# Re-laying VectorE's and TensorE's steps in the gates phase of a graph layer with routed experts, on one core

## The chip, the cores and the metric

The kernel runs on one core of one Trainium2 chip. The metric is the device time of that core in microseconds (us), from the first to the last instruction of one execution with what lies around it. A core has five engines that run their own instruction queues and wait for each other by semaphores: TensorE (PE: matmuls and transposes), VectorE (DVE), ScalarE (ACT), GpSimd (POOL) and SyncE (SP, which here only issues DMAs).

## The reference

128 graphs of 128 nodes with 128 features pass a gated graph layer, then a layer of eight experts of which each node uses two.

```python
x = x + gnn(layernorm(x), adj, ...)          # ends in a gated unit:
    # r = sigmoid(gi_r + gh_r); z = sigmoid(gi_z + gh_z)
    # n = tanh(gi_n + r * gh_n); return (1 - z) * n + z * x
x = x + ffn(layernorm(x), router_w, w1, w2, w3)
    logits = flat @ router_w.T
    probs = softmax(logits)
    topk_probs, topk_idx = top_k(probs, 2)
    topk_probs = topk_probs / (sum(topk_probs) + 1e-09)
    ...                                      # out = sum of gate * expert(x) over the two
```

## The kernel before

The program has phases: weights, "states" (layer norm, messages, the spectra of the convolution), the convolution in the frequency domain, "gates", and the experts' tiles. The gates phase handles 32 groups of four graphs (GB = 4, so 512 columns). It is a software pipeline written out by hand: `gates_body(st)` is written once for each engine, and `st.has(-k)` marks the steps that a turn g of the loop does for group g-k. Each engine runs its own copy of the loop in its own order, and named semaphores tie them (`after` waits; `after_apart` waits in an instruction apart). Turns 8 to 27 are a hardware loop of four turns unrolled; the turns before and behind it are written out with constant counts, and their waits need no register work.

For a group the steps go through the engines like this (lines of the kernel before):

- turn g (step 0): PE transforms the convolution back (L1530 to L1533, `conv2_ps`), DVE forms `ysum` (L1201), ACT makes `y` and its half-precision part `yh` (L970, L972), DVE the rest `yl` (L1229), PE the products of `yh` and `yl` (second use of L1515 to L1517, `gates_ps`). Before them PE makes 18 products of the state (first use of the same lines); the last three of them wait for `npre` of the group before.
- turn g+1 (step -1): ACT `rt`, `zt` (L961, L963), DVE `rhn`, `npre` (L1192, L1195), ACT `nn` (L966), POOL `dxn` (L855), DVE `zd`, `gru` (L1233, L1236), PE transposes `gru` (L1570).
- turn g+2 (step -2): DVE adds the input (`rows[..X2]`, L1187). This rewrites a buffer of four in turn, so it waits on `scattered[l]`: the four scatter DMAs of group g-4, which POOL issued one turn earlier, must have landed. Then DVE's statistics (L1043, L1047), and POOL the reciprocal root: `varpb` and the power (L864, L866, `ln2_power`).
- turn g+3 (step -3): DVE `nbias` (L1179), which waits for that power, ACT the normalized `xn2` (L983), PE transposes it (L1559), ACT `xn2T` (L994), PE the router's logits (L1576); POOL `xn2l` (L860).
- turn g+4 (step -4): DVE the eight largest of each logit row (L1216), `lshift` (L1218), their indices (L1220), `picks` (L1223); ACT `lexp` (L975); DVE the softmax sum and the gate weights (L1239 to L1245); PE the `rank` (L1550 to L1553); DVE the slots (L1258 to L1266).
- turn g+5 (step -5): POOL scatters the group's rows by four indirect DMAs (L848), two ahead of `dxn` and two behind it.

SP issues for each turn the loads of `y` and `x`, then, after `dxn`, the load of the saved states (768 KB), and two transposing loads of expert weights.

The lines that set the order on DVE at the start of a turn:

```python
if st.has(-3):
    after_apart(dve, ln2_power, g(-3) + 1)
    dve.scalar_tensor_tensor(out=nbias[p], ...).then_inc(ln2_rstd, 1)
if st.has(-2):
    after(dve, gruT_ps, g(-2) + 1)
    after(dve, scattered[l], st.turn(-2, LANES) * GB * 16)
```

Of the kernel before, what the change touches and what calls it, by code (L numbers as in the profile page):

```python
# [8 lines left out]
I32 = mybir.dt.int32  # L9
# [4 lines left out]
P = 128  # L14
GB = 4
# [66 lines left out]
def build(nc, x, adj, w_se, b_se, conv1_w, bn1_g, bn1_b, bn1_m, bn1_v, conv2_w, bn2_g, bn2_b, bn2_m, bn2_v,  # L82
# [25 lines left out]
    with ExitStack() as ctx:  # L108
# [3 lines left out]
        def sem(name):  # L112
            return ctx.enter_context(nc.semaphore(name))
# [49 lines left out]
        SHIFT_STEP = 7  # L163
        PICK_STEPS = 7
        SLOT_STEPS = 4

# [110 lines left out]
        lshift, lexp = [small() for _ in range(2)]  # L277
        topi = carve(GB * NE).bitcast(mybir.dt.uint32).rearrange("p (b e) -> p b e", b=GB)
        prob = small(GB * TOPK)
        CLASSES = TOPK * NE  # L280
# [610 lines left out]
        def _(act):  # L891
# [64 lines left out]
            def gates_body(st):  # L956
# [69 lines left out]
        def _(dve):  # L1026
# [147 lines left out]
            def gates_body(st):  # L1174
                g = st.g
                if st.has(-3):
                    p = st.side(-3)
                    after_apart(dve, ln2_power, g(-3) + 1)
                    dve.scalar_tensor_tensor(out=nbias[p], in0=mvb[p][:, :, 0], scalar=-1.0, in1=rstdb[p], op0=ALU.mult, op1=ALU.mult).then_inc(ln2_rstd, 1)  # L1179
                if st.has(-2):  # L1180
# [15 lines left out]
                if st.has(0):  # L1196
# [5 lines left out]
                                             op0=ALU.mult, op1=ALU.add).then_inc(ysum_ready, 1)  # L1202

                n = [0]

                def step(ins):
                    n[0] += 1
                    ins.then_inc(pick_step, 1)
                    after_apart(dve, pick_step, g(-4) * PICK_STEPS + n[0])

                if st.has(-4):
                    p = st.side(-4)
# [8 lines left out]
                    step(ins)  # L1221
# [4 lines left out]
                if st.has(0):  # L1226
                    after(dve, yh_ready, g(0) + 1)
                    after(dve, gates_ps, g(-1) + 1)
                    dve.tensor_tensor(yl, y, yh, ALU.subtract).then_inc(yl_ready, 1)  # L1229
                if st.has(-1):  # L1230
                    after(dve, dxn_ready, g(-1) + 1)
                    after(dve, zt_ready, g(-1) + 1)
                    dve.scalar_tensor_tensor(out=zd, in0=zt, scalar=1.0, in1=dxn, op0=ALU.add, op1=ALU.mult).then_inc(zd_ready, 1)  # L1233
                    after(dve, zd_ready, g(-1) + 1)
                    after(dve, gruT_ps, g(-2) + 1)
                    dve.scalar_tensor_tensor(out=gru, in0=zd, scalar=0.5, in1=nn, op0=ALU.mult, op1=ALU.add).then_inc(gru_ready, 1)  # L1236
                if st.has(-4):
                    dve.wait_ge(lexp_ready, g(-4) + 1)
                    step(dve.tensor_reduce(lsum, lexp, AX.X, ALU.add))  # L1239
                    step(dve.reciprocal(lrec, lsum))  # L1240
                    step(dve.tensor_tensor(prob, lexp[:, :, 0:TOPK], lrec.unsqueeze(2).to_broadcast([P, GB, TOPK]), ALU.mult))  # L1241
                    step(dve.scalar_tensor_tensor(out=den, in0=prob[:, :, 0], scalar=1e-9, in1=prob[:, :, 1], op0=ALU.add, op1=ALU.add))
                    step(dve.reciprocal(dinv, den))
                    for k, at in enumerate((G1, G2)):
                        dve.scalar_tensor_tensor(out=rows[st.lane(-4, LANES)][:, :, at], in0=prob[:, :, k], scalar=1.0 / WS,  # L1245
                                                 in1=dinv, op0=ALU.mult, op1=ALU.mult)
                    assert n[0] == PICK_STEPS, n[0]
                if st.has(-4):
                    p = st.side(-4)
                    n2 = [0]  # L1250

                    def place(ins):
                        n2[0] += 1
                        ins.then_inc(slot_step, 1)
                        return g(-4) * SLOT_STEPS + n2[0]

                    after(dve, rank_ps, g(-4) + 1)
                    n_rank = place(dve.tensor_tensor(rank_of, picks[p], rank, ALU.mult))  # L1258
                    n_sum = place(dve.tensor_reduce(pickedsum, picks[p].rearrange("p b k e -> p k e b"), AX.X, ALU.add))
                    dve.wait_ge(slot_step, n_rank)  # L1260
                    n_slot = place(dve.tensor_reduce(slotf, rank_of, AX.X, ALU.add))
                    dve.wait_ge(slot_step, n_sum)
                    place(dve.tensor_tensor(carry[:, :, :], carry[:, :, :], pickedsum, ALU.add))
                    dve.wait_ge(slot_step, n_slot)
                    dve.tensor_copy(rows[st.lane(-4, LANES)][:, :, D1].bitcast(I32), slotf[:, :, 1])
                    dve.tensor_copy(slot[st.lane(-4, LANES)], slotf[:, :, 0]).then_inc(slots_ready, 1)  # L1266
                    assert n2[0] == SLOT_STEPS
                if st.has(-2):
                    l, p = st.lane(-2, LANES), st.side(-2)
                    r = rows[l]  # L1270
                    ids = r[:, :, D2].bitcast(I32)
                    dve.tensor_scalar(ids, ids, float(LANES * W), None, ALU.add)
# [95 lines left out]
        def _(pe):  # L1368
# [152 lines left out]
            def gates_body(st):  # L1521
                g = st.g
                if st.has(0):
# [4 lines left out]
                    for b in range(GB):  # L1528
# [15 lines left out]
                    after(pe, npre_ready, g(0))  # L1544
                    product(bank[3][:, :], 2 * 3 + 1, mh, ml, True, False)
                if st.has(-4):
                    after(pe, picks_ready, g(-4) + 1)
# [7 lines left out]
                if st.has(-3):  # L1555
# [4 lines left out]
                    ins.then_inc(xn2T_ps, 1)  # L1560
                if st.has(0):
                    after(pe, yl_ready, g(0) + 1)
                    for gate, o in ((0, 1), (1, 2), (2, 3)):
                        ins = product(bank[o][:, :], gate * 3, yh, yl, False, True)
                    ins.then_inc(gates_ps, 1)
                if st.has(-1):
# [4 lines left out]
                    ins.then_inc(gruT_ps, 1)  # L1571
                if st.has(-3):
                    after(pe, xn2T_ready, g(-3) + 1)
                    after(pe, slots_ready, g(-4) + 1)
                    for b in range(GB):
                        ins = pe.matmul(bank[7][:, b * NE:(b + 1) * NE], xn2T[:, b * P:(b + 1) * P], routerT[:, :], start=True, stop=True)  # L1576
                    ins.then_inc(logits_ps, 1)

# [102 lines left out]
```

## Time and profile before

| | before |
|---|---|
| median of 3 runs | 1306.95 us (1306.33 to 1311.88) |
| profiled execution | 1306.68 us, span 1304.6 us |
| turns 4 to 7 of the gates phase (span 386.16 to 436.75) | 50.59 us |
| turns 8 to 27 (436.75 to 705.90) | 269.15 us |
| turns 28 to 31 (705.90 to 757.90) | 52.00 us |

A turn is counted from one start of L1187 on DVE to the next. The span is what the profiler saw from the first to the last instruction; the device time has about 2 us around it. Busy time of TensorE is no measure of its work alone, as its matmuls overlap.

### The profile page before, as it was taken

How to read it: one execution, taken by the hardware profiler on the slowest of the kernel's cores; microseconds unless marked ns; L12 is line 12 of the kernel's file. 1: busy time of each engine (PE TensorE's matmuls, PEld its weight loads, DVE VectorE, ACT ScalarE, POOL GpSimd, SP SyncE). 2: the span in 40 equal slices, each digit the busy share in tenths (PEclk: the TensorE clock that was granted, in tenths of full speed). 3: DMA queues.
4: the chain of work that ended last, by engine and by line, in shares of the span. 5: the costliest groups of instructions: out<-in, count | busy, mean ns of one | idle time of the engine just before them, and what ended most of it. 6: DMA issues, size and time to landing. Idle time of an engine off the chain costs nothing.

```text
span 1304.6 us, 36771 instructions
## 1 busy us (share of the span) xinstructions
PE 1108.7 (85%) x9490; PEld 815.4 (62%) x9491; DVE 972.2 (75%) x3436; ACT 736.2 (56%) x1688; POOL 671.9 (52%) x761
## 2 busy tenths in 40 slices
PE   4999999889798888888878842999999849999994
PEld 2777777648554444444444431788888748888884
DVE  4688888585368877777777872788888838888884
ACT  2788887783255544545455440566666526666663
POOL 4245454106225656556565662466666626666664
PEclk9999999999899888889988865999999979999997
DMA  6966666445656555545555115997887745555451
GB/s 167 259 199 217 194 222 192 160 95 160 215 143 162 156 163 149 166 138 158 148 154 151 60 50 154 212 218 202 218 216 200 176 79 121 125 131 125 116 139 50
DMA packets 288539, 207.54 MB, mean 159 GB/s; under 512 B 149959, under 2 KB 265138, under 8 KB 288466
## 3 DMA queue, kind: packets, MB, share of 16 engines
q1 hardware_dynamic: 270962, 161.52, 47.4%
q0 software_dynamic: 17504, 45.13, 11.0%
q8 instruction: 36, 0.59, 0.2%
q14 instruction: 37, 0.30, 0.1%
HBM read 94.56 MB, written 88.67 MB: 140 GB/s over the span
## 4 chain that ended last, share of the span: by engine, by line
PE 47%; DVE 22%; issue 14%; POOL 7%; SPq 4%; ACT 2%; DMA 2%; DVEq 1%; POOLq 0%; ACTq 0%
PE bank L1617 7%; PE bank L1619 6%; PE bank L1618 6%; PE bank L1632 3%; PE bank L1631 3%; PE bank L1633 3%; POOL spare L866 3%; PE bank L1448 2%; POOL out_dram L882 2%; DVE spare L1043 2%; DVE work L1233 2%; DVE work L1192 2%; PE bank L1416 2%; DVE spare L1241 2%; PE bank L1435 2%
## 5 line engine op out<-in xcount | busy, mean ns | idle before, releaser
L1002 ACT ACTIVATE slots<-bank 128x256 f32<-128x256 f32 x426 | 162.9, 382 | 213.1 <-PE bank L1619 203.8
L1617 PE MATMUL bank<-slots,spectral 128*128 128x256 f16 x852 | 236.1, 277 | 45.9 <-DMA slots<-routed 21.7
L1322 DVE SCALAR_TENSOR_TENSOR slots<-bank,slots 128x256 f32<-128x256 f32 x426 | 179.4, 421 | 110.9 <-ACT slots L1002 109.2
L1618 PE MATMUL bank<-slots,spectral 128*128 128x256 f16 x852 | 235.0, 276 | 0.0
L1619 PE MATMUL bank<-slots,work 128*128 128x256 f16 x852 | 234.9, 276 | 0.0
L882 POOL DMA_INDIRECT joined<-work,slots x142 | 140.4, 989 | 114.0 <-issue 63.9
L882 POOL DMA_INDIRECT out_dram<-work,slots x142 | 141.4, 996 | 106.6 <-issue 58.7
L1328 DVE TENSOR_TENSOR slots<-slots 128x256 f16<-128x256 f32 x426 | 177.5, 417 | 2.3 <-issue 2.3
L1007 ACT ACTIVATE slots<-slots 128x256 f16<-128x256 f32 x426 | 174.1, 409 | 2.8 <-DVE slots L1322 2.8
L1631 PE MATMUL bank<-spectral,slots 128*128 x852 | 152.2, 219 | 4.3 <-DVE work L1343 4.2
L1633 PE MATMUL bank<-spectral,slots 128*128 x852 | 150.9, 219 | 2.0 <-issue 2.0
L1632 PE MATMUL bank<-work,slots 128*128 x852 | 151.1, 220 | 1.0 <-issue 1.0
L848 POOL DMA_INDIRECT routed<-work,spare x128 | 130.6, 1020 | 32.8 <-issue 32.5
L1617 PEld LDWEIGHTS bank<-slots,spectral 128*128 x852 | 83.6, 98 | 71.7 <-issue 54.9
L966 ACT ACTIVATE work<-work,coef 128x512 f32<-128x512 f32 x32 | 23.1, 722 | 148.6 <-DVE work L1195 148.6
L1619 PEld LDWEIGHTS bank<-slots,work 128*128 x852 | 84.3, 99 | 11.5 <-issue 0.3
L1631 PEld LDWEIGHTS bank<-spectral,slots 128*128 128x128 f16 x852 | 83.3, 98 | 9.7 <-issue 8.2
L1618 PEld LDWEIGHTS bank<-slots,spectral 128*128 x852 | 84.4, 99 | 7.2
L1343 DVE SCALAR_TENSOR_TENSOR work<-bank,work 128x128 f32<-128x128 f32 x284 | 86.0, 346 | 0.8 <-PE bank L1633 0.8
L1633 PEld LDWEIGHTS bank<-spectral,slots 128*128 128x128 f16 x852 | 83.4, 98 | 3.3 <-issue 3.3
L1515 PE MATMUL bank<-slots,gwh 128*128 128x512 f16 x192 | 85.0, 443 | 0.0
L1632 PEld LDWEIGHTS bank<-work,slots 128*128 128x128 f16 x852 | 83.2, 98 | 2.7
(258 smaller groups left out, 2898.3 us busy)
## 6 DMA issues: line engine op xcount, KB each, us to landing
saved_states<-slots SPq DMA_DIRECT2D x32, 768.0 KB, 4.7
slots<-saved_states SPq DMA_DIRECT2D x32, 768.0 KB, 4.6
work<-routed SPq DMA_DIRECT2D x71, 260.0 KB
xring<-in_x_dram SPq DMA_DIRECT2D x64, 256.0 KB, 3.1
work<-joined SPq DMA_DIRECT2D x71, 130.0 KB
conv_spectrum<-xring SPq DMA_DIRECT2D x33, 256.0 KB, 2.3
work<-in_adj_dram SPq DMA_DIRECT2D x32, 256.0 KB, 3.6
work<-conv_spectrum SPq DMA_DIRECT2D x32, 256.0 KB
```

The costliest lines, as they stand in the source:

```text
L848: pool.indirect_dma_start(routed, bass.IndirectOffsetOnAxis(ap=slot[p][:, b:b + 1], axis=0), rows[p][:, b, 0:ROW], None).then_inc(scattere ...
L882: pool.indirect_dma_start(to, bass.IndirectOffsetOnAxis(ap=dest[d][:, b:b + 1], axis=0), tile[l][:, b, X2:X2 + width], None).then_inc(lane ...
L1002: act.activation(act1[c], h1_of(st, 0, c), ACT.Silu, scale=1.0 / WS).then_inc(act1_ready, 1)
L1007: act.activation(hidh[st.side(off)][c], hid[c], ACT.Copy).then_inc(hidh_ready, 1)
L1322: dve.scalar_tensor_tensor(out=hid[c], in0=h3_of(st, off, c), scalar=1.0 / WS, in1=act1[c], op0=ALU.mult, op1=ALU.mult).then_inc(hid_ready, 1)
L1328: dve.tensor_tensor(hidl[s][c], hid[c], hidh[s][c], ALU.subtract).then_inc(hidl_ready, 1)
L1617: pe.matmul(o, hi[:, at], xh, start=True, stop=False)
L1618: pe.matmul(o, hi[:, at], xl, start=False, stop=False)
L1619: ins = pe.matmul(o, lo[:, at], xh, start=False, stop=True)
L1631: pe.matmul(o, hidh[s][c][:, cols], w2h[:, at], start=c == 0 and b == 0, stop=False)
L1632: pe.matmul(o, hidh[s][c][:, cols], w2l[:, at], start=False, stop=False)
L1633: ins = pe.matmul(o, hidl[s][c][:, cols], w2h[:, at], start=False, stop=c == EC - 1 and b == GT - 1)
```

## The change

Six things are changed, all in the gates phase:

1. DVE: `nbias` (step -3) no longer opens the turn; it stands behind `ysum`.
2. DVE: `lshift`, which subtracted the maximum from all eight values of each row, is gone. A `tensor_scalar` negates the maxima (`negmax`, 128x4), and ACT takes the exponential of the unshifted values with that as its bias, one activation for each of the four graphs instead of one for all.
3. DVE: the gate weights are e_k / (e_1 + e_2 + 1e-9 * sum), without dividing by the sum first: one reciprocal and the product `prob` are gone, one small addition is new.
4. DVE: the small dependent steps are set between large ones (`yl` before `picks`, the sum before `zd`, and so on), and the slots' steps are mixed with the weights' steps.
5. PE: the three `yh`/`yl` product groups stand ahead of `rank` and of the `xn2` transposes.
6. PE: the logits are no longer the last step of a turn but stand behind the back transform of the next turn.

```diff
@@ scalar
+                    after(act, slots_ready, g(-5) + 1)
+                    for b in range(GB):
+                        ins = act.activation(lexp[:, b, :], top[:, b, :], ACT.Exp, bias=negmax[:, b:b + 1])
+                    ins.then_inc(lexp_ready, 1)
-                    act.activation(lexp, lshift, ACT.Exp).then_inc(lexp_ready, 1)
@@ vector, the new order from ysum on
+                if st.has(-3):
+                    after_apart(dve, ln2_power, g(-3) + 1)
+                    dve.scalar_tensor_tensor(out=nbias[p], ...).then_inc(ln2_rstd, 1)
                 if st.has(-4):
                     for b in range(GB):
                         ins = dve.max(top[:, b, :], logits[:, b, :])
-                    step(ins)
-                    dve.tensor_tensor(lshift, top, top[:, :, 0:1].to_broadcast([P, GB, NE]), ALU.subtract).then_inc(lshift_ready, 1)
+                    maxima = mark(ins)
+                    after_apart(dve, pick_step, maxima)
+                    dve.tensor_scalar(negmax, top[:, :, 0], -1.0, None, ALU.mult).then_inc(lshift_ready, 1)
...
-                    step(dve.reciprocal(lrec, lsum))
-                    step(dve.tensor_tensor(prob, lexp[:, :, 0:TOPK], lrec.unsqueeze(2).to_broadcast([P, GB, TOPK]), ALU.mult))
-                    step(dve.scalar_tensor_tensor(out=den, in0=prob[:, :, 0], scalar=1e-9, in1=prob[:, :, 1], op0=ALU.add, op1=ALU.add))
-                    step(dve.reciprocal(dinv, den))
+                    second_added = mark(dve.scalar_tensor_tensor(out=den, in0=lsum, scalar=1e-9, in1=lexp[:, :, 1], op0=ALU.mult, op1=ALU.add))
...
+                    both_added = mark(dve.scalar_tensor_tensor(out=lrec, in0=den, scalar=1.0, in1=lexp[:, :, 0], op0=ALU.mult, op1=ALU.add))
...
+                    inverted = mark(dve.reciprocal(dinv, lrec))
@@ tensor
+                if st.has(-4):
+                    after(pe, xn2T_ready, g(-4) + 1)
+                    for b in range(GB):
+                        ins = pe.matmul(bank[7][:, b * NE:(b + 1) * NE], xn2T[:, b * P:(b + 1) * P], routerT[:, :], start=True, stop=True)
```

How the instructions then stand. First DVE, in the hardware loop, from the statistics of one turn to `picks` of the next; before (spare holds the small tiles, work the large ones, bank is the accumulator memory):

```order
L1047 BN_AGGR spare<-spare 128x2 x3
L1179 SCALAR_TENSOR_TENSOR spare<-spare 128x4 [waits ln2_power]
L1187 TENSOR_TENSOR work<-bank,xring 128x4x128 [waits scattered3,x_landed3,gruT_ps]
L1192 SCALAR_TENSOR_TENSOR work<-work 128x512 [waits npre_ready,rt_ready,hn_ready]
L1195 SCALAR_TENSOR_TENSOR work<-bank,work 128x512 [waits nn_ready,rhn_ready]
L408 REGISTER_ALU
L1201 SCALAR_TENSOR_TENSOR work<-bank,coef,slots 128x512 [waits yh_ready,states_landed1,conv2_ps]
L1216 MAX spare<-bank 128x8 [waits logits_ps]
L1216 MAX spare<-bank 128x8 x3
L408 ISA
L1218 TENSOR_TENSOR spare<-spare 128x32 [waits pick_step]
```

and of the changed kernel at the same place:

```order
L1199 SCALAR_TENSOR_TENSOR work<-bank,work 128x512 [waits nn_ready,rhn_ready]
L406 REGISTER_ALU
L1205 SCALAR_TENSOR_TENSOR work<-bank,coef,slots 128x512 [waits yh_ready,states_landed1,conv2_ps]
L1210 SCALAR_TENSOR_TENSOR spare<-spare 128x4 [waits ln2_power]
L1215 MAX spare<-bank 128x8 [waits logits_ps]
L1215 MAX spare<-bank 128x8 x3
L406 ISA
L1218 TENSOR_SCALAR spare<-spare 128x4 [waits pick_step]
L1220 MAX_INDEX spare<-spare,bank 128x8 x4
L1225 TENSOR_TENSOR work<-work 128x512 [waits gates_ps,yh_ready]
L406 REGISTER_ALU
L1230 TENSOR_TENSOR spare<-enum,spare 128x4x8 [waits pick_step]
```

The wait for `ln2_power` moved from ahead of the four large operations to behind them, and `yl` (L1229 before, L1225 now) from behind `picks` to ahead of it.

Then PE, from the last state product of a turn to the next turn's; before:

```order
L1517 MATMUL bank<-slots,gwl 128x512
L1550 MATMUL bank<-spare,tri 128x64 [waits slots_ready,picks_ready]
...
L1559 MATMUL bank<-ident,work 128x128 [waits xn2T_ready,xn2_ready]
L1559 MATMUL bank<-ident,work 128x128 x3
L1515 MATMUL bank<-work,gwh 128x512 [waits yl_ready]
...
L1570 MATMUL bank<-ident,work 128x128 [waits x2_ready,gru_ready]
L1570 MATMUL bank<-ident,work 128x128 x3
L1576 MATMUL bank<-routerT,spare 128x8 [waits slots_ready,xn2T_ready]
L1576 MATMUL bank<-routerT,spare 128x8 x3
L1530 MATMUL bank<-table,work 128x128 [waits ysum_ready,y_landed1]
```

and of the changed kernel, from the first product of `yh`:

```order
L1515 MATMUL bank<-work,gwh 128x512 [waits yl_ready]
...
L1562 MATMUL bank<-spare,tri 128x64 [waits slots_ready,picks_ready]
...
L1571 MATMUL bank<-ident,work 128x128 [waits xn2T_ready,xn2_ready]
L1571 MATMUL bank<-ident,work 128x128 x3
L1577 MATMUL bank<-ident,work 128x128 [waits x2_ready,gru_ready]
L1577 MATMUL bank<-ident,work 128x128 x3
L1530 MATMUL bank<-table,work 128x128 [waits ysum_ready,y_landed1]
...
L1539 MATMUL bank<-routerT,spare 128x8 [waits slots_ready,xn2T_ready]
L1539 MATMUL bank<-routerT,spare 128x8 x3
```

`rank` now waits in the queue behind nine products, and the logits stand behind the 16 matmuls of the back transform. POOL's and SP's own instructions and their order are the same.

## Rows read from the trace of the kernel before

**Rows 1.** Windows: length, busy PE, PEld, DVE, ACT, POOL, clock, DMA share, GB/s.
```profile
386.16:436.75 50.59, 43.30 (x277) 24.10 (x277) 43.01 (x182) 26.59 (x53) 27.21 (x29) 0.97 0.60 154
436.75:705.90 269.15, 224.84 (x1279) 119.14 (x1277) 206.54 (x900) 132.48 (x260) 155.58 (x160) 0.89 0.54 153
705.90:757.90 52.00, 45.15 (x241) 23.43 (x240) 42.76 (x182) 26.50 (x52) 30.75 (x32) 0.85 0.24 79
605.50:608.50 3.00, 3.00 (x9) 1.09 (x8) 2.25 (x13) 0.72 (x2) 1.15 (x1) 0.50 1.01 313
```

**Rows 2.** DVE's waits, 400 to 760: us in total, times, longest.
```profile
DVE spare L1179 <- POOL spare L866: 46.3, 27, 1.8
DVE work L1233 <- issue: 1.9, 1, 1.9
```

**Rows 3.** Timeline of DVE, one turn: start, us, instruction.
```profile
598.55 0.69 DVE L1187 TENSOR_TENSOR work<-bank,xring 128x512 f32<-128x512 f32 x1 [0.16 <-issue]
601.68 1.12 DVE L1218 TENSOR_TENSOR spare<-spare 128x32 f32<-128x32 f32 x1 [0.15 <-DVE spare L1216]
...
605.68 0.18 DVE L1239 TENSOR_REDUCE spare<-spare 128x4 f32<-128x32 f32 x1
606.01 0.18 DVE L1240 RECIPROCAL spare<-spare 128x4 f32<-128x4 f32 x1 [0.15 <-DVE spare L1239]
606.34 0.66 DVE L1241 TENSOR_TENSOR spare<-spare 128x8 f32<-128x8 f32 x1 [0.15 <-DVE spare L1240]
...
607.79 0.24 DVE L1245 SCALAR_TENSOR_TENSOR work<-spare 128x4 f32<-128x4 f32 x2
...
608.48 0.17 DVE L1265 CAST work<-spare 128x4 int32<-128x4 f32 x1
608.56 0.16 DVE L1266 CAST spare<-spare 128x4 int32<-128x4 f32 x1
...
609.71 0.38 DVE L1047 BATCH_NORM_AGGREGATE spare<-spare 128x2 f32<-128x6 f32 x4
```

**Rows 4.** Timeline of POOL, the same turn.
```profile
597.04 1.04 POOL L866 TENSOR_TENSOR spare<-spare,half 128x4 f32<-128x4 f32 x1 [0.18 <-POOL spare L864]
...
599.71 0.97 POOL L848 DMA_INDIRECT routed<-work,spare  x1 [0.30 <-issue]
601.50 1.26 POOL L855 TENSOR_TENSOR work<-slots,work 128x512 f32<-128x512 f32 x1 [0.82 <-ACT work L966]
...
604.21 1.06 POOL L848 DMA_INDIRECT routed<-work,spare  x1 [0.30 <-issue]
605.83 1.15 POOL L860 TENSOR_TENSOR work<-work 128x512 f16<-128x512 f32 x1 [0.56 <-ACT work L991]
...
610.71 1.04 POOL L866 TENSOR_TENSOR spare<-spare,half 128x4 f32<-128x4 f32 x1 [0.18 <-POOL spare L864]
```

**Rows 5.** L848's DMAs: the one issued at 604.21, then 769.8 to 793.7.
```profile
DMA to landing us min/median/max: 4.9/4.9/4.9
DMA to landing us min/median/max: 2.4/2.6/5.5
```

**Rows 6.** Timeline of PE, the same turn.
```profile
601.05 0.38 PE L1515 MATMUL bank<-slots,gwh 128*128 128x512 f16 x1
601.26 0.38 PE L1516 MATMUL bank<-slots,gwh 128*128 128x512 f16 x1
...
603.96 0.20 PE L1550 MATMUL bank<-spare,tri 128*128 128x64 f16 x1 [2.10 <-DVE spare L1223]
...
606.20 0.63 PE L1515 MATMUL bank<-work,gwh 128*128 128x512 f16 x1
```

**Rows 7.** Timeline of DVE in turn 32, POOL's xn2l from 764.91.
```profile
760.25 0.19 DVE L1218 TENSOR_TENSOR spare<-spare 128x32 f32<-128x32 f32 x1
...
764.44 1.74 DVE L1245 SCALAR_TENSOR_TENSOR work<-spare 128x4 f32<-128x4 f32 x2
```

**Rows 8.** Timeline of ACT, the turn of rows 3.
```profile
602.84 0.23 ACT L975 ACTIVATE spare<-spare 128x32 f32<-128x32 f32 x1 [0.24 <-DVE spare L1218]
```

More of the change, by code:

```diff
@@ L163, in build @@
         SHIFT_STEP = 7
-        PICK_STEPS = 7
-        SLOT_STEPS = 4
+        PICK_STEPS = 10
         def carver(space):
@@ L276, in build @@
         top = small()
-        lshift, lexp = [small() for _ in range(2)]
+        lexp = small()
         topi = carve(GB * NE).bitcast(mybir.dt.uint32).rearrange("p (b e) -> p b e", b=GB)
-        prob = small(GB * TOPK)
+        negmax = carve(GB)
         CLASSES = TOPK * NE
@@ L385, in build @@
         pick_step = sem("pick_step")
-        slot_step = sem("slot_step")
         scattered = [sem(f"scattered{i}") for i in range(LANES)]
@@ L1175, in gates_body, with mark @@
                 g = st.g
[L1176 to L1179, printed above, removed]
+                marks = [0]
+                def mark(ins):
+                    marks[0] += 1
+                    ins.then_inc(pick_step, 1)
+                    return g(-4) * PICK_STEPS + marks[0]
                 if st.has(-2):
@@ L1216, in gates_body @@
                         ins = dve.max(top[:, b, :], logits[:, b, :])
-                    step(ins)
-                    dve.tensor_tensor(lshift, top, top[:, :, 0:1].to_broadcast([P, GB, NE]), ALU.subtract).then_inc(lshift_ready, 1)
+                    maxima = mark(ins)
+                    after_apart(dve, pick_step, maxima)
+                    dve.tensor_scalar(negmax, top[:, :, 0], -1.0, None, ALU.mult).then_inc(lshift_ready, 1)
                     for b in range(GB):
                         ins = dve.max_index(topi[:, b, :], top[:, b, :], logits[:, b, :])
-                    step(ins)
+                    indices = mark(ins)
+                if st.has(0):
+                    after(dve, yh_ready, g(0) + 1)
+                    after(dve, gates_ps, g(-1) + 1)
+                    dve.tensor_tensor(yl, y, yh, ALU.subtract).then_inc(yl_ready, 1)
+                if st.has(-4):
+                    p = st.side(-4)
+                    after_apart(dve, pick_step, indices)
                     for k in range(TOPK):
@@ L1225, in gates_body @@
                     ins.then_inc(picks_ready, 1)
[L1226 to L1229, printed above, removed]
+                    after_apart(dve, lexp_ready, g(-4) + 1)
+                    summed = mark(dve.tensor_reduce(lsum, lexp, AX.X, ALU.add))
                 if st.has(-1):
@@ L1244, in gates_body @@
-                    for k, at in enumerate((G1, G2)):
-                        dve.scalar_tensor_tensor(out=rows[st.lane(-4, LANES)][:, :, at], in0=prob[:, :, k], scalar=1.0 / WS,
-                                                 in1=dinv, op0=ALU.mult, op1=ALU.mult)
-                    assert n[0] == PICK_STEPS, n[0]
-                if st.has(-4):
[L1249 to L1264, printed above, removed]
@@ new lines, in gates_body @@
+                    p, r = st.side(-4), rows[st.lane(-4, LANES)]
+                    after_apart(dve, pick_step, second_added)
+                    both_added = mark(dve.scalar_tensor_tensor(out=lrec, in0=den, scalar=1.0, in1=lexp[:, :, 0], op0=ALU.mult, op1=ALU.add))
+                    after_apart(dve, picks_ready, g(-4) + 1)
+                    counted = mark(dve.tensor_reduce(pickedsum, picks[p].rearrange("p b k e -> p k e b"), AX.X, ALU.add))
+                    after_apart(dve, pick_step, both_added)
@@ new lines, in gates_body @@
+                    inverted = mark(dve.reciprocal(dinv, lrec))
+                    after(dve, rank_ps, g(-4) + 1)
+                    placed = mark(dve.tensor_tensor(rank_of, picks[p], rank, ALU.mult))
+                    after_apart(dve, pick_step, inverted)
+                    for k, at in enumerate((G1, G2)):
+                        dve.scalar_tensor_tensor(out=r[:, :, at], in0=lexp[:, :, k], scalar=1.0 / WS, in1=dinv, op0=ALU.mult, op1=ALU.mult)
+                    mark(dve.tensor_tensor(carry[:, :, :], carry[:, :, :], pickedsum, ALU.add))
@@ L1265, in gates_body @@
+                    after_apart(dve, pick_step, placed)
+                    found = mark(dve.tensor_reduce(slotf, rank_of, AX.X, ALU.add))
+                    assert marks[0] == PICK_STEPS, marks[0]
+                if st.has(-2):
+                    ids = rows[st.lane(-2, LANES)][:, :, D2].bitcast(I32)
+                    dve.tensor_scalar(ids, ids, float(LANES * W), None, ALU.add)
+                if st.has(-4):
+                    after_apart(dve, pick_step, found)
                     dve.tensor_copy(rows[st.lane(-4, LANES)][:, :, D1].bitcast(I32), slotf[:, :, 1])
@@ L1534, in gates_body @@
                     ins.then_inc(conv2_ps, 1)
+                if st.has(-4):
+                    after(pe, xn2T_ready, g(-4) + 1)
+                    after(pe, slots_ready, g(-5) + 1)
+                    for b in range(GB):
+                        ins = pe.matmul(bank[7][:, b * NE:(b + 1) * NE], xn2T[:, b * P:(b + 1) * P], routerT[:, :], start=True, stop=True)
+                    ins.then_inc(logits_ps, 1)
+                if st.has(0):
                     after(pe, states_landed[l], (st.turn(0, LANES) + 1) * 16)
@@ L1545, in gates_body @@
                     product(bank[3][:, :], 2 * 3 + 1, mh, ml, True, False)
+                if st.has(0):
+                    after(pe, yl_ready, g(0) + 1)
+                    for gate, o in ((0, 1), (1, 2), (2, 3)):
+                        ins = product(bank[o][:, :], gate * 3, yh, yl, False, True)
+                    ins.then_inc(gates_ps, 1)
                 if st.has(-4):
@@ L1560, in gates_body @@
                     ins.then_inc(xn2T_ps, 1)
[L1561 to L1565, printed above, removed]
                 if st.has(-1):
@@ L1571, in gates_body @@
                     ins.then_inc(gruT_ps, 1)
[L1572 to L1577, printed above, removed]
             gates_loop(pe, gates_body, 0)
```

16 lines of the change are left out of this document (5 added, 11 removed).

## Prediction

> **What bounds the kernel now.** I read the busy shares by window first, then who waits for whom, then one turn of the loop on each engine. In the 20 turns of the hardware loop a turn takes 269.15 / 20 = 13.46 us, and no engine is full: VectorE (DVE) is busy 206.54 of 269.15 us, TensorE (PE) 224.84 [rows 1]. But DVE has one large wait, `nbias` for GpSimd's (POOL's) power, 46.3 us in 27 turns, 1.8 us in a turn of the loop [rows 2]. The rest of DVE's turn is one unbroken row: from `x2` at 598.55 to the end of the last L1047 at 609.71 + 0.38 = 610.09 it is 11.54 us, with no wait longer than 0.16 [rows 3]. So the turn is a circle: DVE's statistics end, POOL's power ends 0.62 + 1.04 = 1.66 us later (610.71 in [rows 4] against 610.09), `nbias`, then DVE's 11.5 us again. PE waits for DVE (2.10 us for `picks`) and so does everything else [rows 6]. Outside the loop the turns cost 50.59 / 4 = 12.6 us (turns 4 to 7) and 13.0 us (28 to 31) [rows 1].
>
> **Part 1, `nbias` moved.** Its wait goes if the power ends before DVE has done four large operations. The power ends 1.66 us after the statistics; `x2` to the start of L1218 is 601.68 - 598.55 = 3.13 us, of which the four large ones are about 2.6. Hidden, with 0.9 to spare. ScalarE (ACT) gets `nbias` 2.8 us later in the turn, but it is busy 6.6 us of 13.46 [rows 1], and `xn2` stands there behind `yh` anyway: price nothing, up to 1 us if ACT had no room.
>
> **Parts 2 to 4, DVE's own row.** L1218 took 1.12 us in the loop and 0.19 in turn 32 [rows 3, 7]. The difference is POOL: `dxn` runs from 601.50 to 602.76 and L1218, started at 601.68, ends with it at 602.80 [rows 3, 4]. L1241 (0.66) ends at 607.00, and POOL's `xn2l` at 606.98. Without such a meeting `negmax` costs about 0.2: -0.86. The chain L1239 to L1245 is 607.79 - 605.68 = 2.11 us: each dependent step starts 0.33 after the one before it (605.68, 606.01, 606.34), where independent small ones start 0.08 apart (608.48, 608.56) [rows 3]. Four steps remain of five, each behind something else; I take 0.14 each, 0.56: -1.55. `picks` behind `yl` saves its gap of 0.15, `nbias` comes into the row with 0.2. DVE's row without any wait: 11.54 - 0.86 - 1.55 - 0.15 + 0.2 = 9.2 us. Four exponentials of a quarter of the row cost ACT at most 4 x 0.23 instead of 0.23 [rows 8], 0.7 more, in front of `xn2`; that lies in ACT's idle half, and DVE asks for `lexp` after 1.3 us of other work. If that cover were gone, 0.7.
>
> **What the meetings with POOL cost.** DVE operations with both inputs in SBUF stood still while a POOL tensor operation ran (above, and L1245 with 1.74 us for two small steps while `xn2l` ran from 764.91 [rows 7]). In the new order `rhn` comes 0.6 us after `x2`, where the power may now run; `yl` and `picks` meet `dxn`; weights and `carry` may meet `xn2l`. POOL's three operations are 1.04 + 1.26 + 1.15 = 3.45 us [rows 4], so the cost is 0 to 3.45 a turn. Before, 0.9 + 0.45 was paid on two of three. I take 1.4, as much as then: DVE's row S = 10.6.
> The Trainium skill, GPSIMD Engine Reference, section Key points, says that POOL's SBUF interfaces are shared, with contention for DVE instructions in a 2-port mode or with two SBUF inputs. The trace agrees for two SBUF inputs (1.12 us against 0.19). By that rule `negmax` could be held as well as `lshift` was; then its 0.86 us is not saved, and the total would also be 12 higher.
> A second rule speaks against part 4: VectorE: DVE Perf Modes, section Rules for kernel authors, says that the pipe is drained between chained operations regardless, so that only the number of operations counts. The trace shows otherwise here (0.33 apart when dependent, 0.08 when not). By the rule some 0.9 us of my saving on the row would not come, and as half of it shows in T (below), the total would be 28 x 0.45 = 12 higher, 1257.
>
> **Which wait is next.** Not DVE's row but its first wait, `scattered`. `x2` of turn g+1 rewrites the rows that POOL scattered in turn g. Before, the fourth scatter was issued at 604.21 and landed 4.9 us later [rows 5], at 609.1; `x2` came 2.9 us behind it, at 612.0. Now the same path: from the end of the statistics 1.66 to the end of the power; two scatters to 600.68, that is 2.60 from the power's end at 598.08 (0.15 to the next operation); `dxn` 1.26; so 5.67. The fourth scatter starts 604.21 - 602.76 = 1.45 later, and lands 4.9 later: 12.0 us. The statistics are those of turn g-1, the `x2` that of turn g+1, two turns from `x2` of g-1, which is S before them: 2T = S + 12.0 = 22.6, T = 11.3 us for a turn of the loop. DVE's row alone would allow 10.6. The landing is bounded by 2.6 (the end, where no state is loaded) and by about 5.5 [rows 5].
>
> **Part 5 and 6, PE.** At full clock products start 0.21 to 0.22 apart, at half clock twice that [rows 6]; PE's busy time is 224.84 / 20 = 11.24 us a turn, of which 3.0 at half clock (below) did 1.5 us of work: 9.7 at full clock, an estimate from these. Before, PE stands still 2.10 us for `picks`, and from 605.5 to 608.5 the clock is 0.50, which is 1.2 GHz [rows 1]; the loop's mean of 0.89 says 0.22 x 13.46 = 3.0 us in each turn. With the nine `yh` products directly behind the state products, PE waits some 1.5 us for `yl` and little else. I expect the full clock. `rank` now comes 1.95 + 0.4 us behind `yl`, at 8.2 us in the turn; DVE reaches `rank_of` at about 8: 0.2 at most, inside the 1.4. The logits behind the back transform are done 2 us ahead of `max`: nothing.
>
> **The sum.** Loop: 20 x (13.46 - 11.3) = 43.2. Turns 4 to 7, where waits need no register work and both S and POOL's path are shorter (12.6 before, 0.85 less than in the loop; I take 0.4): T = 10.9, 50.59 - 43.6 = 7.0. Turns 28 to 31: two at 10.9, two at 10.0 (no state load, so landings of 2.6 and DVE's row decides), and a stall of 1.8 with no releaser before L1233 that I leave in [rows 2]: 52.00 - 43.6 = 8.4. Turns 2, 3 and 32 to 35: 3. Together 61.6 from the profiled 1306.68: 1245.1. The median is 0.3 higher; I say 1245.
>
> **The rivals.**
> A, the forecast (scatter landing sets the turn): 0.45.
> B, scatters land sooner, or POOL's queue runs further ahead: T = 10.3 in the loop, 9.8 outside. 20 x 3.15 + 11 + 11 + 3 = 88: 1219. For it the 2.6 us at the end, against it 4.9 in the loop. 0.22.
> C, PE keeps its stretch at half clock: the nine products take 3.8 us instead of 1.95, `rank` comes 1.9 later, S = 12.5, T = 12.2 in the loop, 11.7 outside: 20 x 1.25 + 3.7 + 3.7 + 2 = 34: 1272. For it that PE still idles 1.5 us and then has light work (`rank`, transposes). 0.18.
> D, DVE is held at all three of POOL's operations, as the skill's rule allows: S = 9.2 + 3.45, or 12.9 with `negmax` held, T = 12.5: about 27 off, 1280. 0.08.
> E, slower: PE falls to half clock and stays there; 9.7 becomes 19 us, T = 19, 1306.7 + 20 x 5.5 + 8 x 6.2 = 1466. It decides from 7.6 us of half clock in a turn on (9.7 + 3.8 > 13.5), where 3.0 are seen. 0.04.
> F, the change does nothing: the power's wait follows `nbias` to its new place. POOL would have to end it 1 us later than it does, queued behind `xn2l`. 0.03.
>
> **Range and chances.** 1216 to 1280 takes in A, B, C and most of D. Beyond about 0.5% a measurement of this kernel tells a change from none. Faster 0.93, same 0.03, slower 0.04.
>
> **What would show it.** In the profile of the changed kernel: no wait of `nbias` for POOL; a new wait of `x2`, about 0.7 us a turn, put down to a DMA or to issue; DVE's reductions and reciprocal without gaps; PE's clock near 1.0 in the loop; starts of `x2` 11.3 apart. Wrong if `x2` never waits (B), if the clock's mean stays near 0.89 (C), or if `rhn`, `yl` or `negmax` take over 1.2 us in most turns (D).

## The result and the profile after

The changed kernel takes 1275.05 us (median of 4 runs, 1271.41 to 1277.59) against 1306.64 of the kernel before beside it: a ratio of 0.975, 95% interval 0.971 to 0.979. That is 31.6 us less; I had forecast 61.6 less, 1245. The profiled execution of the changed kernel has a span of 1273.9 us.

Windows of the changed kernel over turns 8 to 27, 4 to 7 and 28 to 31 (each from one start of `x2` to another; columns as in [rows 1]: length, busy PE, PEld, DVE, ACT, POOL, clock, DMA share, GB/s):

```profile
433.48:676.58 243.10, 212.85 (x1277) 116.76 (x1276) 217.06 (x881) 143.91 (x320) 164.90 (x159) 0.92 0.59 169
383.99:433.48 49.49, 44.72 (x290) 25.21 (x288) 40.03 (x177) 30.09 (x67) 30.46 (x30) 0.97 0.66 167
676.58:724.84 48.26, 39.68 (x237) 21.87 (x235) 40.61 (x176) 28.67 (x64) 32.95 (x31) 0.93 0.24 80
```

Against [rows 1] the loop gained 26.1 us (13.46 to 12.16 us a turn), turns 4 to 7 gained 1.1 and turns 28 to 31 gained 3.7: 30.9 in all, against a span that is 30.7 shorter. DVE has fewer instructions in the loop (881 instead of 900) and is busy longer (217.06 instead of 206.54 us). That is the first thing to see: some of its instructions take longer than they take when they run undisturbed.

DVE's waits in the loop of the changed kernel:

```profile
DVE work L1191 <- DMA routed<-work,spare: 10.9, 11, 2.2
DVE spare L1255 <- PE bank L1565: 7.5, 10, 2.3
DVE spare L1218 <- DVE spare L1215: 3.1, 20, 0.2
```

The wait of `nbias` for the power of [rows 2] is gone. Two new ones are there: `x2` (L1191 now) for the scatter's landing, and `rank_of` (L1255 now) for `rank`.

Two turns in DVE's timeline of the changed kernel (start, us, instruction, wait before it):

```profile
579.92 0.69 DVE L1191 TENSOR_TENSOR work<-bank,xring 128x512 f32<-128x512 f32 x1 [0.98 <-DMA routed<-work,spare]
...
583.13 1.64 DVE L1218 TENSOR_SCALAR spare<-spare 128x4 f32<-128x4 f32 x1 [0.16 <-DVE spare L1215]
...
585.27 0.67 DVE L1225 TENSOR_TENSOR work<-work 128x512 f16<-128x512 f32 x1
...
587.78 0.18 DVE L1253 RECIPROCAL spare<-spare 128x4 f32<-128x4 f32 x1
588.26 0.22 DVE L1255 TENSOR_TENSOR spare<-spare,bank 128x64 f32<-128x64 f16 x1 [0.30 <-PE bank L1565]
588.47 1.21 DVE L1258 SCALAR_TENSOR_TENSOR work<-spare 128x4 f32<-128x4 f32 x2
...
591.23 0.38 DVE L1048 BATCH_NORM_AGGREGATE spare<-spare 128x2 f32<-128x6 f32 x4
591.52 0.66 DVE L1191 TENSOR_TENSOR work<-bank,xring 128x512 f32<-128x512 f32 x1
...
596.17 1.53 DVE L1230 TENSOR_TENSOR spare<-enum,spare 128x32 f16<-128x32 f32 x2
...
599.70 1.59 DVE L1258 SCALAR_TENSOR_TENSOR work<-spare 128x4 f32<-128x4 f32 x2
...
602.83 0.38 DVE L1048 BATCH_NORM_AGGREGATE spare<-spare 128x2 f32<-128x6 f32 x4
604.02 0.69 DVE L1191 TENSOR_TENSOR work<-bank,xring 128x512 f32<-128x512 f32 x1 [0.81 <-DMA routed<-work,spare]
```

and POOL's, over the same stretch:

```profile
583.46 1.28 POOL L853 TENSOR_TENSOR work<-slots,work 128x512 f32<-128x512 f32 x1
...
588.48 1.17 POOL L858 TENSOR_TENSOR work<-work 128x512 f16<-128x512 f32 x1 [0.80 <-ACT work L992]
...
592.22 1.46 POOL L864 TENSOR_TENSOR spare<-spare,half 128x4 f32<-128x4 f32 x1 [0.18 <-POOL spare L862]
...
596.26 1.27 POOL L853 TENSOR_TENSOR work<-slots,work 128x512 f32<-128x512 f32 x1
...
599.00 0.99 POOL L846 DMA_INDIRECT routed<-work,spare  x1 [0.30 <-issue]
600.02 1.16 POOL L858 TENSOR_TENSOR work<-work 128x512 f16<-128x512 f32 x1
```

Read them side by side. `negmax`, four elements a partition, takes 1.64 us and ends at 584.77, when `dxn` (583.46 + 1.28 = 584.74) ends. In the next turn `negmax` gets by and the two `picks` take 1.53, to 597.70, over `dxn`'s end at 597.53. The two weight steps take 1.21 and 1.59 us beside `xn2l` (0.24 when undisturbed). The turns alternate: 11.60 us with no wait at its end, then 12.50 with one of 0.81 for the fourth scatter, issued at 599.00 and needed at 604.02, 5.0 us later. PE's clock is at half (1.2 GHz) in eight stretches of the loop, 3.5 to 7.5 us long, and at full in the rest. The first line below lies in the last but one of these stretches; the second covers 74 us without any, in which the turns still alternate between 11.6 and 12.5 to 12.75 us:

```profile
579.20:584.30 5.10, 5.10 (x14) 1.79 (x15) 4.19 (x10) 1.99 (x3) 4.37 (x5) 0.50 0.47 153
585.00:659.00 74.00, 60.51 (x391) 33.27 (x390) 67.40 (x274) 44.54 (x102) 50.98 (x50) 1.00 0.59 168
```

### The profile page after: what moved, and what is told of

Its sections match the earlier page's. It is cut to its first block, busy times and chain, and to the rows that moved or that the text cites. A ratio compares the mean times of both kernels' runs of the same rounds, so it can differ in the third digit from the quotient of the medians.

```text
span 1273.9 us, 36886 instructions
## 1 busy us (share of the span) xinstructions
PE 1094.5 (86%) x9490; PEld 814.0 (64%) x9491; DVE 975.3 (77%) x3404; ACT 755.4 (59%) x1784; POOL 688.1 (54%) x761
## 4 chain that ended last, share of the span: by engine, by line
PE 57%; issue 12%; DVE 10%; DMA 7%; POOL 7%; SPq 4%; ACT 2%; DVEq 0%; POOLq 0%; ACTq 0%
PE bank L1618 7%; PE bank L1620 6%; PE bank L1619 6%; DMA routed<-work,spare 4%; PE bank L1633 3%; PE bank L1632 3%; PE bank L1634 3%; PE bank L1448 3%; PE bank L1515 3%; POOL routed L846 2%; PE bank L1516 2%; PE bank L1517 2%; PE bank L1435 2%; PE bank L1431 2%; PE bank L1416 2%
## 5 line engine op out<-in xcount | busy, mean ns | idle before, releaser
L846 POOL DMA_INDIRECT routed<-work,spare x128 | 140.7, 1099 | 33.0 <-issue 32.8
L1515 PE MATMUL bank<-slots,gwh 128*128 128x512 f16 x192 | 78.2, 407 | 2.3 <-DVE work L1199 2.3
```

Source lines behind the costliest of these rows:

```text
L846: pool.indirect_dma_start(routed, bass.IndirectOffsetOnAxis(ap=slot[p][:, b:b + 1], axis=0), rows[p][:, b, 0:ROW], None).then_inc(scattere ...
```

## The experiments

Below, a **hold** is what a DVE instruction takes beyond its bare duration: its mean in the loop less the bare one (0.17 us for 128x4, 0.19 for 128x32, 0.69 for 128x512, as these forms take elsewhere), times its count, over 20 turns. For the changed kernel: `negmax` 0.93 - 0.17 = 0.76, `picks` 2 x (0.49 - 0.19) = 0.61, weights 2 x (0.66 - 0.17) = 0.99, together 2.4 us a turn. The table gives the turns 8 to 27 of every kernel's profiled execution, in us a turn; "own" is what is left of the turn, small waits for other things included. "Power", "landing" and `rank` are the waits of `nbias` for POOL's power, of `x2` for a scatter's landing and of `rank_of` for `rank`. Each ratio is to runs of the kernel before taken beside that kernel, with medians of 1305.8 to 1307.2.

| kernel | median us | ratio to before (95%) | turn | holds | power | landing | `rank` | own |
|---|---|---|---|---|---|---|---|---|
| before | 1306.6 | | 13.46 | 1.34 | 1.8 | 0 | 0 | 10.3 |
| algebra_only | 1299.9 | 0.994 to 0.997 | 13.14 | 1.35 | 1.8 | 0 | 0 | 10.0 |
| nbias_only | 1291.7 | 0.985 to 0.990 | 13.00 | 2.49 | 0 | 0.2 | 0 | 10.3 |
| nbias_back | 1308.4 | 1.000 to 1.002 | 13.66 | 0.88 | 1.8 | 0 | 1.9 | 9.1 |
| nbias_pe_back | 1281.3 | 0.978 to 0.983 | 12.47 | 1.79 | 1.8 | 0.05 | 0 | 8.8 |
| changed kernel | 1275.1 | 0.971 to 0.979 | 12.16 | 2.37 | 0 | 0.55 | 0.4 | 8.8 |
| x2_late | 1279.6 | 0.974 to 0.981 | 12.22 | 2.14 | 0 | 0 | 0.85 | 9.2 |
| pe_back | 1271.8 | 0.971 to 0.976 | 12.05 | 2.31 | 0 | 0.65 | 0 | 9.1 |
| pe_x2late | 1274.0 | 0.974 to 0.978 | 12.06 | 2.76 | 0 | 0.05 | 0 | 9.2 |
| pe_xn2l | 1265.8 | 0.967 to 0.973 | 12.13 | 1.10 | 0 | 0.95 | 0 | 10.1 |
| pe_dxn | 1253.5 | 0.955 to 0.961 | 11.82 | 1.18 | 0 | 0.85 | 0 | 9.8 |
| pe_both_late | 1228.1 | 0.936 to 0.942 | 10.63 | 0 | 0 | 0.3 | 0 | 10.3 |
| both_late | 1226.5 | 0.937 to 0.941 | 10.64 | 0.05 | 0 | 0.4 | 0 | 10.2 |

The last four carry 0.6 (one operation) or 1.2 us (two) of POOL's former work in "own"; less that, "own" is 8.8 to 9.5 in every kernel with the re-laid steps and 10.0 to 10.3 in the three without. The 9.5 (pe_xn2l) has 0.4 of waiting for the `gru` transposes in it.

**nbias_only**: the first part of the change alone, on the kernel before.

```diff
-                if st.has(-3):                      # first in the turn
-                    after_apart(dve, ln2_power, g(-3) + 1)
-                    dve.scalar_tensor_tensor(out=nbias[p], ...)
...
                     dve.scalar_tensor_tensor(out=ysum, ...)
+                if st.has(-3):
+                    after_apart(dve, ln2_power, g(-3) + 1)
+                    dve.scalar_tensor_tensor(out=nbias[p], ...)
```

> The kernel before with one edit: the nbias step stands behind ysum, nothing else. Theory L (the turn is set by DVE's row with its holds by POOL, and by two turns = row + path from the statistics to the landed fourth scatter, 12.4 us): row 11.54 + 0.2 = 11.8, two turns 24.2, so 12.0 to 12.2 us a turn and about 1277 us, the whole gain of the change by its first part, with x2 waiting for the scatter's landing in some turns. Rival R (the re-laid steps are what shortened the turn): a turn of 12.7 or more, 1288 us or more.

Measured 1291.65 us and 13.00 a turn. Theory L misses by 15 us; the numbers are those of rival R, so about half of the gain is not `nbias`'s. Why moving `nbias` alone gives no more is in the holds, which theory L had kept as they were: the 1.8 us of waiting went, and 1.15 us of holds and 0.2 of waiting for the landing came back for them. Three rows of the grouped instructions, DVE in the loop (busy us, mean ns, idle before):

```profile
L1223 DVE TENSOR_TENSOR spare<-enum,spare 128x32 f16<-128x32 f32 x40 | 23.8, 634 | 2.9
L1241 DVE TENSOR_TENSOR spare<-spare 128x8 f32<-128x8 f32 x20 | 22.1, 1105 | 3.0 <-DVE spare L1240 2.3
L1218 DVE TENSOR_TENSOR spare<-spare 128x32 f32<-128x32 f32 x20 | 16.8, 841 | 3.1 <-DVE spare L1216 3.1
```

L1223 was never held before; now it is, at 634 ns a step.

**nbias_back**: the changed kernel with `nbias` first again (the same edit backwards).

> The changed kernel with nbias back as the first step of the turn. Theory L: DVE's row 10.9 to 11.2 (POOL's power no longer meets rhn) plus 1.8 of waiting for the power, no wait for the scatter: 12.7 to 13.0 us a turn, 1287 to 1294 us. If the algebra and the interleaving gave nothing: 13.4 a turn, 1305. If they gave the sum I had put (2.4 us a turn): 11.2 to 11.5, below 1265.

Measured 1308.37 and 13.66 a turn: nothing is left of parts 2 to 6 together, and theory L is wrong here by 14 us or more. The waits of DVE in the loop say why:

```profile
DVE spare L1255 <- PE bank L1565: 37.5, 20, 2.0
DVE spare L1187 <- POOL spare L864: 35.9, 20, 1.8
```

`rank` is waited for in all 20 turns, 1.9 us each. On PE the nine `yh` products follow a stop of 2.5 us for `yl`, run at half clock, and `rank` stands behind them:

```profile
604.28 0.61 PE L1515 MATMUL bank<-work,gwh 128*128 128x512 f16 x1 [2.54 <-DVE work L1225]
...
605.54 0.63 PE L1515 MATMUL bank<-work,gwh 128*128 128x512 f16 x1
...
606.82 0.64 PE L1515 MATMUL bank<-work,gwh 128*128 128x512 f16 x1
...
607.73 0.19 PE L1562 MATMUL bank<-spare,tri 128*128 128x64 f16 x1
```

**pe_back**: the changed kernel with TensorE's order of before.

```diff
                     product(bank[3][:, :], 2 * 3 + 1, mh, ml, True, False)
-                if st.has(0):                       # yh products, back behind the transposes
-                    after(pe, yl_ready, g(0) + 1)
-                    ...
...
+                if st.has(-3):                      # logits last in the turn; the same step goes from behind conv2
+                    after(pe, xn2T_ready, g(-3) + 1)
+                    ...
```

> The changed kernel with TensorE's order of before (rank and the xn2 transposes ahead of the yh products, logits last in the turn). Theory L: DVE's wait for rank (0.3 us, now and then 2.3) goes, TensorE waits 2 us for picks again and has a stretch at half clock in most turns, the time stays within 6 us of 1275. Rival C (TensorE's order and clock set the turn): over 10 us slower than 1275, 12.8 us a turn or more.

Measured 1271.79, the time as theory L had it; no difference from the changed kernel can be told (the intervals overlap). The stretch at half clock in most turns did not come: there are seven of about 4 us in the 20 turns, and the loop's mean clock is 0.95. `rank` is no longer waited for, the landing a little more (13.0 instead of 10.9 us in the loop), and `x2` waits for the `gru` transposes, 5.0 us in the loop (in the table they are part of "own").

**x2_late**: the changed kernel with `x2` behind `npre`.

```diff
-                if st.has(-2):                      # ahead of rhn
-                    after(dve, scattered[l], st.turn(-2, LANES) * GB * 16)
-                    dve.tensor_tensor(rows[l][:, :, X2:X2 + P], ...)
...
                     dve.scalar_tensor_tensor(out=npre, ...)
+                if st.has(-2):
+                    after(dve, scattered[l], st.turn(-2, LANES) * GB * 16)
+                    dve.tensor_tensor(rows[l][:, :, X2:X2 + P], ...)
```

> The changed kernel with x2 (and its wait for the scatter's landing) behind rhn and npre instead of ahead of them, 1.3 us later in the turn. Theory L: the wait of about 0.9 us in every second turn goes, all turns of the loop take 11.6 to 11.7, and turns 4 to 7 lose their two waits of 2.2: 1259 to 1264 us. Rival (the landing is only a symptom, POOL's queue sets the pace): the wait moves with x2 and the time stays 1275, within 4.

Measured 1279.56 (1274.4 to 1287.4; the profiled execution is the slowest of the four). Theory L missed. The rival's time was missed by less than the runs scatter, but its mechanism is not there, as the wait did not move with `x2`: the landing was waited for no longer (0.4 us in the loop instead of 10.9). Still the time did not fall: `rank` took over about as much, and "own" rose by 0.4 us a turn, which I did not trace.

```profile
DVE spare L1255 <- PE bank L1565: 17.0, 20, 2.0
...
DVE work L1199 <- DMA routed<-work,spare: 0.4, 1, 0.4
```

So I formed theory M: three limits lie within some tenths of a us, DVE's row with its holds, the landing, and `rank` behind the products.

**nbias_pe_back**: `nbias` first and TensorE's order of before, that is, parts 2 to 4 alone (both edits above).

> The changed kernel with both nbias first in the turn and TensorE's order of before: VectorE's and ScalarE's parts 2 to 4 alone on the kernel before. Theory M (three limits close together: DVE's row with holds, the scatter's landing, and DVE's wait for rank, which TensorE's new order puts behind nine products): rank no longer waits (1.9 us a turn in the kernel with nbias first and the new order), so 11.9 to 12.4 us a turn, 1270 to 1285 us. Rival (parts 2 to 4 save nothing because POOL holds take it back): 13.2 or more, 1300 or more.

Measured 1281.31 and 12.47 a turn, as theory M had it (its upper end was 12.4). The holds are on `negmax` (0.88 us) and on `ids` (0.9), an operation with one input in SBUF that is bare (0.16) in the changed kernel; here it runs beside `xn2l`:

```profile
L1265 DVE TENSOR_SCALAR work<-work 128x4 int32<-128x4 int32 x20 | 21.4, 1070 | 0.0
```

With `nbias` first, TensorE's new order costs 27 us (1308.4 against 1281.3); with `nbias` moved it costs nothing that can be told.

**algebra_only**: parts 2 and 3 alone, each step behind the one before it.

```diff
-                    dve.tensor_tensor(lshift, top, top[:, :, 0:1].to_broadcast([P, GB, NE]), ALU.subtract)
+                    dve.tensor_scalar(negmax, top[:, :, 0], -1.0, None, ALU.mult)
...
                     step(dve.tensor_reduce(lsum, lexp, AX.X, ALU.add))
-                    step(dve.reciprocal(lrec, lsum)); step(... prob ...); step(... den ...); step(dve.reciprocal(dinv, den))
+                    step(... den = lsum * 1e-9 + lexp[1] ...); step(... lrec = den + lexp[0] ...); step(dve.reciprocal(dinv, lrec))
```

> The kernel before with parts 2 and 3 only: negmax for lshift, four biased exponentials, and the shorter formula for the weights, all steps in the order of before, one after the other. Theory M: the chain of dependent steps keeps its 0.33 us a step and has four instead of five, of which one was held by POOL: 1.3 instead of 2.1 us; 12.6 to 12.9 us a turn, 1286 to 1294 us, so that 5 to 12 us of the 25 that parts 2 to 4 gave together come from the interleaving. If interleaving gives nothing: 1281, as parts 2 to 4 together. If only interleaving counts: above 1300.

Measured 1299.93, 13.14 a turn: 5.9 us by the medians against before (1305.82 beside it), 6 us above the range I expected, because the hold moved instead of going (1.35 us, the weights instead of `prob`). In the timeline of DVE the chain still steps at 0.32 to 0.34:

```profile
600.95 0.18 DVE L1242 TENSOR_REDUCE spare<-spare 128x4 f32<-128x32 f32 x1
601.29 0.17 DVE L1243 SCALAR_TENSOR_TENSOR spare<-spare 128x4 f32<-128x4 f32 x1 [0.16 <-DVE spare L1242]
601.60 0.17 DVE L1244 SCALAR_TENSOR_TENSOR spare<-spare 128x4 f32<-128x4 f32 x1 [0.15 <-DVE spare L1243]
601.92 0.18 DVE L1245 RECIPROCAL spare<-spare 128x4 f32<-128x4 f32 x1 [0.15 <-DVE spare L1244]
602.25 0.78 DVE L1247 SCALAR_TENSOR_TENSOR work<-spare 128x4 f32<-128x4 f32 x2
```

The order of the steps is the larger part: 18.6 us between this kernel and nbias_pe_back, which differs from it only in part 4 ("own" 10.0 and 8.8, although the holds are 0.4 higher).

**pe_x2late**: both edits, so that neither the landing nor `rank` is waited for.

> The changed kernel with x2 behind npre and TensorE's order of before: neither the landing nor rank should be waited for. Theory M: DVE's row of 9.2 plus holds of 2.2 to 2.4 is left, 11.5 to 11.7 us a turn, 1258 to 1265 us, although each of the two edits alone gave 3 us or nothing. Rival (TensorE with its stretch at half clock sets the turn): 12.0 or more, 1270 or more.

Measured 1274.02, 12.06 a turn: not below pe_back, and inside the rival's numbers. Both waits are gone (1.4 us together in the loop) and the holds rose to 2.76, `yl` above all: on DVE

```profile
L1225 DVE TENSOR_TENSOR work<-work 128x512 f16<-128x512 f32 x20 | 42.9, 2144 | 2.5
L1258 DVE SCALAR_TENSOR_TENSOR work<-spare 128x4 f32<-128x4 f32 x40 | 31.2, 820 | 0.8
```

So although the time is the rival's, it is not TensorE that sets the turn here: PE waits about 30 us for DVE in this loop, and DVE 0.6 us for PE. What is left is 9.2 of DVE's own and 2.8 of holds.

**pe_dxn** and **pe_xn2l**: on pe_back, one of POOL's two tensor operations is moved to DVE.

```diff
-                    pool.tensor_tensor(dxn, xT[st.lane(-1, LANES)], nn, ALU.subtract).then_inc(dxn_ready, 1)
+                    dve.tensor_tensor(dxn, xT[st.lane(-1, LANES)], nn, ALU.subtract).then_inc(dxn_ready, 1)   # behind picks
```

> The changed kernel with TensorE's order of before and dxn computed on DVE (behind picks) instead of on POOL. Theory M: DVE gets 0.6 us more of its own work and loses the holds by dxn of 1.2 to 1.4; POOL's path to the fourth scatter is 1.3 shorter: 10.9 to 11.3 us a turn, 1243 to 1252 us, with negmax, yl and picks at their bare durations (0.17, 0.67, 0.18). If the holds don't come from POOL's tensor operations but from its DMA issuing, they stay and the turn gets longer, 12.6, about 1283.

> The changed kernel with TensorE's order of before and only xn2l moved from POOL to DVE (behind the statistics). Theory M: the holds of the weights and of ids (1.0 to 1.3 us a turn) go, 0.6 of DVE's own work comes, negmax, yl and picks stay held by dxn (about 1.1): 11.4 to 11.7 us a turn, 1258 to 1266 us. If the holds by xn2l were only in the shadow of another wait (landing): no change from 1272.

pe_dxn: 1253.52, 11.82 a turn. `negmax` fell to 0.23 us and `yl` to its bare duration (`picks` were bare in pe_back too), so these holds were `dxn`'s and not the DMA issuing's; the turn is 0.5 above what I expected and the time 1.5, because the weights stay held by `xn2l` (1.1) and the landing is still waited for (0.85). pe_xn2l: 1265.83, inside the expected time, but 12.13 a turn in the loop and not 11.4 to 11.7: of the 1.2 us of holds that went, 0.6 were DVE's new work, and the rest turned into waits for the landing (18.9 us in the loop) and for the `gru` transposes (8.4). Its gain lies in the turns outside the loop.

**pe_both_late** and **both_late**: both operations on DVE and `x2` behind `npre`, with TensorE's order of before and of the changed kernel.

> The one before with xn2l on DVE as well (behind the statistics) and x2 behind npre. Theory M: DVE's row is 9.2 + 1.2 + at most 0.5 for the power = 10.4 to 10.9, no hold by dxn or xn2l; TensorE at 9.7 plus its half-clock share is then as near: 10.6 to 11.2 us a turn, 1237 to 1250 us. If TensorE is the bound already: no faster than the kernel with dxn alone.

> dxn and xn2l on DVE and x2 behind npre, with TensorE's order as changed (parts 5 and 6) instead of that of before (which took 1228 us). Theory M: DVE waits for rank behind the nine products, 0.3 to 0.7 us a turn: 10.8 to 11.2 us a turn, 1232 to 1242 us. Rival: with a turn this short TensorE has no gap left in the new order and stays at full clock, so rank comes in time and the new order is the better one, 1218 to 1226 us.

1228.07 and 1226.54 us, the fastest of all: a ratio of 0.939 to before (0.937 to 0.941) for both_late. pe_both_late's turn of 10.63 is in theory M's range, its time 9 us below it. No hold over 0.05 us a turn is left, and against pe_x2late, where the landing and `rank` were not waited for either, the turn is 1.43 shorter: about the 2.76 of holds less 1.2 of new work and 0.25 more of waiting for the landing. A stretch of both_late's DVE:

```profile
559.64 0.69 DVE L1217 TENSOR_TENSOR work<-work 128x512 f16<-128x512 f32 x1
560.25 0.29 DVE L1222 TENSOR_TENSOR spare<-enum,spare 128x32 f16<-128x32 f32 x2
560.46 0.69 DVE L1228 TENSOR_TENSOR work<-slots,work 128x512 f32<-128x512 f32 x1
...
563.14 0.24 DVE L1255 SCALAR_TENSOR_TENSOR work<-spare 128x4 f32<-128x4 f32 x2
```

L1228 is `dxn`, 0.69 us here against 1.27 on POOL; `yl` and `picks` around it are bare. The two orders of TensorE give the same time. For both_late that is 5.5 us below theory M's range and 0.5 above the rival's; of the rival's account, `rank` in time is right (it was waited for once, 0.4 us), the full clock too (0.99), but the new order is no better than the old.

## Why the prediction was right, and by how much not

The time lies inside my range of 1216 to 1280, but near its slow end: nearer to rivals C (1272) and D (1280) than to the forecast (A, 1245), and the gain is half of what I had put. That the range held owes much to the rivals it took in. The way was right; term by term:

1. **`nbias` moved, its wait gone**: right. It is worth 15.5 us alone (nbias_only) and 33 within the rest (nbias_back against the changed kernel), where 1.8 us in each of 28 turns would be 50.
2. **DVE's own row 9.2 us**: right within the scatter of the table (8.8 to 9.2). The gain from dependent steps set apart was real; the rule of the Trainium skill, VectorE: DVE Perf Modes, section Rules for kernel authors, by which only the number of operations counts, does not hold here: 0.32 us from one dependent step to the next, and 18.6 us between two kernels with the same operations in another order.
3. **Holds 1.4 us a turn, "as much as then"**: this is the step that failed. They are 2.4. My bounds held (0 to 3.45), my choice in them did not. In the turn of 11.60 in the timeline, own 8.9, holds 2.4 and 0.3 of waiting for `rank` add up to what I had called S. The section Key points of the GPSIMD Engine Reference in the Trainium skill names DVE instructions in a 2-port mode beside those with two SBUF inputs. The trace agrees for two SBUF inputs (`picks` 0.49 us on average instead of 0.19). `negmax`, a `tensor_scalar` with one input, was held too, 0.93 us on average instead of 0.17; that it ran in such a mode no run here shows.
4. **The landing is the next wait, and 2T = S + 12.0**: the path is right and visible in every second turn. From the end of the statistics at 591.61 to the `x2` that waits, 604.02, is 12.4 us. 0.4 of it is the power, which takes 1.46 instead of 1.04 while DVE's `rhn` runs (592.10 to 592.78); the rest is as I had added it up, the landing 5.0 instead of 4.9. From `x2` at 579.92 to 591.61 is 11.7, so two turns take 24.1, 12.05 each. Of the 0.86 us a turn that were missing, half of S's error (11.7 instead of 10.6) is 0.55, half of the path's 0.2, and the last 0.1 is about what three turns with longer waits for `rank` (1.2 to 2.3) add. But the landing is not the only bound, as I had it: with its wait away (x2_late) the turn was no shorter. DVE's row with its holds, and `rank`, lie within some tenths of it.
5. **PE at full clock, `rank` inside the 1.4**: wrong. The clock is 0.92 in the loop instead of 0.89, with eight stretches at half clock in the 20 turns, and `rank` is waited for 0.4 us a turn on top of the holds. That has a part of rival C in it; C as the bound is not borne out, as the turns alternate in the same way at full clock, and pe_back, where `rank` is not waited for, takes the same time.
6. **Turns 4 to 7, 7.0 us**: wrong, they gave 1.1. `x2` waited 2.30 and 2.20 us for landings there: scatters issued at 402.07 and 427.02 were waited for until 408.64 and 433.48, 6.5 us, beyond the 5.5 I had as the upper end. Why they land later there was not tried. `rank` was waited for nearly as long, and in turns 28 to 31 it is the larger wait. DVE's waits in turns 4 to 7, then in 28 to 31:

```profile
DVE work L1191 <- DMA routed<-work,spare: 4.5, 2, 2.3
DVE spare L1255 <- PE bank L1565: 3.9, 4, 2.1
...
DVE spare L1255 <- PE bank L1565: 4.2, 4, 2.0
DVE work L1191 <- DMA routed<-work,spare: 0.6, 1, 0.6
```

7. The sum by its own terms: loop 26.1 instead of 43.2, turns 4 to 7 1.1 instead of 7.0, turns 28 to 31 3.7 instead of 8.4, and the turns around them nothing instead of 3.

## What to carry to other kernels

When a DVE wait is removed, what comes after it meets POOL at another time: price DVE operations with two SBUF inputs (here also the small `tensor_scalar` ones, `negmax` and `ids`) at up to their duration plus that of POOL's tensor operation, unless they provably don't meet, and look whether DVE can do POOL's work itself (0.69 us for `dxn` against 1.27 and the hold). Several waits of a few tenths behind one another do not add up: taking away one of them gave nothing twice (x2_late, pe_x2late), taking away the holds, with both waits already gone, gave 46 us (pe_x2late to pe_both_late). An order of one engine that is neutral in one kernel can cost 27 us in a neighbour of it.

## What the runs showed of the hardware that I had not expected

A hold can begin before POOL's tensor operation. In x2_late `yl` starts at 598.24 and takes 2.36 us, to 600.60, while `dxn` starts only at 598.75 (to 600.03), right behind a scatter's issue. `yl` ends 0.57 after `dxn`, not far from its own 0.69, as if it had begun only when `dxn` was done:

```profile
598.24 2.36 DVE L1225 TENSOR_TENSOR work<-work 128x512 f16<-128x512 f32 x1
```

```profile
597.77 0.96 POOL L846 DMA_INDIRECT routed<-work,spare  x1 [0.30 <-issue]
598.75 1.28 POOL L853 TENSOR_TENSOR work<-slots,work 128x512 f32<-128x512 f32 x1
```

In both_late the same `yl` runs through a scatter's issue in its bare 0.69 us when no tensor operation follows on POOL. The same shows in the changed kernel's `negmax`, which is held from 583.13 on, while `dxn` starts at 583.46. So the issue alone does not hold it; the hold seems to belong to the tensor operation queued right behind it, which is argued from these rows and not tested. What holds DVE that early stays open.
